# A graph layer with gathered messages: another node order in its first stage, ScalarE beside VectorE there, and seven own-row tiles made in the tail

**Trace summary.** One profiled execution on the slowest core, in us unless ns is written; L12 is line 12 of the kernel. 1 busy time (PEld: TensorE's weight loads), 2 busy tenths in 40 slices (PEclk: granted clock), 3 DMA queues, 4 the chain that ended last, 5 costly groups with the idle time before them and its releaser, 6 DMA issues.

```text
span 935.7 us, 30681 instructions
## 1 busy us (share of the span) xinstructions
PE 846.5 (90%) x12714; PEld 721.2 (77%) x12714; DVE 777.8 (83%) x1149; ACT 344.1 (37%) x421; POOL 690.1 (74%) x712
## 2 busy tenths in 40 slices
PE   4689999999999999999989999999989989989975
PEld 4568888888887777778778778778778878777754
DVE  7788888888888888879888878879888888888864
ACT  4533333333333333333333333333333333333333
POOL 4777777777777777777777777777777777777772
PEclk9899999999999999999999999999999999999997
DMA  5422222222222222222222222222222222222222
GB/s 161 115 67 66 66 66 65 66 68 67 66 66 68 68 68 67 69 66 68 65 69 66 70 66 67 67 69 67 67 67 67 68 69 65 68 66 70 64 55 71
DMA packets 66043, 65.93 MB, mean 70 GB/s; under 512 B 29735, under 2 KB 54300, under 8 KB 65870
## 3 DMA queue, kind: packets, MB, share of 16 engines
q0 software_dynamic: 22144, 45.40, 18.8%
q1 hardware_dynamic: 43172, 17.86, 6.9%
q10 hardware_dynamic: 554, 0.20, 0.1%
HBM read 60.13 MB, written 3.27 MB: 68 GB/s over the span
## 4 chain that ended last, share of the span: by engine, by line
POOL 71%; issue 23%; DVE 2%; PE 1%; DMA 1%; ACT 1%; ACTq 0%; DVEq 0%; POOLq 0%
POOL ring L304 71%; DVE norm L415 1%; DMA proj<-p_sb 0%; DVE stats L421 0%; DMA x_sb<-x 0%; PE ps L873 0%; ACT ps L405 0%; PE ps L839 0%; PE ps L718 0%; DMA ring<-proj,src_sb 0%; DVE norm L688 0%; DVE ps L693 0%; DVE mv L424 0%; DVE t_low L557 0%; ACT p_sb L354 0%
## 5 line engine op out<-in xcount | busy, mean ns | idle before, releaser
L304 POOL DMA_INDIRECT ring<-proj,src_sb x692 | 669.8, 968 | 213.3 <-issue 210.6
L743 PEld LDWEIGHTS ps<-p_parts,hot_t 128*128 128x128 bf16 x8550 | 489.0, 98 | 23.8 <-issue 1.0
L743 PE MATMUL ps<-p_parts,hot_t 128*128 128x128 bf16 x8550 | 498.1, 219 | 0.0
L754 PE MATMUL ps<-ring,ident 128*128 128x512 f32 x456 | 180.9, 520 | 56.0 <-DMA ring<-proj,src_sb 56.0
L481 DVE TENSOR_TENSOR hot_t<-ps,node_of 128x3200 bf16<-128x3200 int16 x113 | 206.1, 1824 | 3.8
L361 ACT ACTIVATE low_sb<-ps 128x896 f32<-128x896 f32 x114 | 104.6, 918 | 281.5 <-PE ps L754 281.5
L537 DVE TENSOR_TENSOR t_low<-ps,t_middle 128x896 bf16<-128x896 f32 x114 | 124.4, 1091 | 81.8 <-ACT t_middle L376 81.5
L754 PEld LDWEIGHTS ps<-ring,ident 128*128 128x128 f32 x456 | 78.4, 191 | 128.4 <-DMA ring<-proj,src_sb 63.7
L529 DVE TENSOR_TENSOR ps<-ps,low_sb 128x896 f32<-128x896 f32 x114 | 125.1, 1097 | 51.3 <-ACT low_sb L361 48.8
L372 ACT CAST t_high<-ps 128x896 bf16<-128x896 f32 x114 | 103.3, 906 | 143.9 <-DVE ps L529 139.1
L376 ACT CAST t_middle<-ps 128x896 bf16<-128x896 f32 x114 | 103.3, 906 | 133.0 <-DVE ps L533 133.0
(11 more groups left out here) (77 smaller groups left out, 336.5 us busy)
## 6 DMA issues: line engine op xcount, KB each, us to landing
ring<-proj,src_sb POOLq DMA_INDIRECT x692
e_raw<-edge_rows SPq DMA_DIRECT2D x116, 63.0 KB
src_all<-src_narrow SPq DMA_DIRECT2D x114, 32.0 KB
proj<-p_sb SPq DMA_DIRECT2D x5, 320.0 KB, 4.6
out<-norm SPq DMA_DIRECT2D x6, 256.0 KB
x_sb<-x SPq DMA_DIRECT2D x4, 320.0 KB, 4.5
w_raw<-w1b_rows SPq DMA_DIRECT2D x1, 441.0 KB
src_sb<-src_cols SPq DMA_DIRECT2D x1, 406.0 KB, 8.3
```

Source lines behind the costliest of these rows:

```text
L304: nc.gpsimd.indirect_dma_start(ring[:, s, t, :], None, proj, bass.IndirectOffsetOnAxis(ap=src_sb[:, g * TPG + t:g * TPG + t + 1], axis=0)) ...
L743: last = nc.tensor.matmul(z_ps[s][:, t * F:(t + 1) * F], hot_t[:, k % HOTS, c, :], p_parts[:, c, part, :], start=False, stop=False)
L754: last = nc.tensor.matmul(z_ps[s][:, lo:hi], ident[:, :], rows[:, lo:hi], start=False, stop=True)
```

**Old kernel.**

- median of 3 runs: 936.95 us
- profiled execution, its own time: 937.49 us
- its span: 935.7 us
- busy: PE, PEld: 846.5, 721.2 us
- busy: DVE, ACT, POOL: 777.8, 344.1, 690.1 us
- chain of waits, by engine: POOL 71%; issue 23%; DVE 2%; PE 1%; DMA 1%; ACT 1%
- last gather issue: starts at 910.4 us
- granted clock at 905 to 910, 910 to 915, 915 to 920, 920 to 925 us: 1.00, 0.80, 0.84, 0.68

**Computes.**

```python
# x (3125, 128), src and dst (103125,) with dst sorted, edge (103125, 3), all float32 / int32
h = relu(layernorm(x))                                   # over the 128 features, eps 1e-5
m = concatenate([h[src], edge], axis=1)                  # (103125, 131)
t = leaky_relu(m @ W1.T, 0.01)                           # (103125, 128)
s = segment_sum(t, dst, 3125)
deg = segment_sum(ones, dst, 3125)
h_N = s / maximum(deg, 1)[:, None]
out = x + relu(concatenate([h, h_N], axis=1) @ W2.T + b2)
```

**Modification.** For x and the table, a partition now holds 25 neighbouring nodes (125 partitions, the last three filled again from the first rows of x), so each transfer moves longer contiguous pieces: x comes in main parts on SyncE's queue and rests on ScalarE's. ScalarE normalizes two of a chunk's five tiles and VectorE three. The ids of the picked tiles are converted to int16 after the second chunk's statistics instead of the fourth's (the store of them is issued ahead of other loads), and two loads of destinations go behind the table stores. Copies of the table to p_sb are shared by ScalarE (chunks 0, 1) and VectorE (chunks 2 to 4); the first parts of p_parts are made from p_sb, and GpSimd no longer makes any of the rests. Since the output keeps the old order, h_t is reordered once (natural_columns, in groups 2 to 6, into the room of norm), x is loaded again in the old order at group 12, and own rows start at group 8: 18 tiles in the loop, 4 and 3 in the tail. The output steps start with the one of a single tile. The tail's counts beyond a window share one place in PSUM.

```diff
+ROWS = NODES // TILES
+assert ROWS * TILES == NODES and ROWS <= P
+MAIN = ROWS // 16 * 16
+FILL = P - ROWS
 TPC = 5
+BY_ACT = 2
 CHUNKS = TILES // TPC
 NPAD = TILES * P
 
...
-OWN_FROM = 2
+OWN_FROM = 8
+TURN_FROM = 2
+X_AGAIN = 12
+OWN_LATE = (4, 3)
...
-        count_ps = [ps[:, b, 2 * P:2 * P + WIN] for b in (7, 6)]
-        count_x = [ps[:, b, 2 * P + WIN:2 * P + 2 * WIN] for b in (7, 6)]
-        degree_cols = ps[:, 7, 4 * WIN:4 * WIN + TILES]
-        own_ps = ps[:, 6, 0:F]
+        count_ps = [ps[:, 7, 2 * P + n * WIN:2 * P + (n + 1) * WIN] for n in range(2)]
+        count_x = ps[:, 7, 3 * P:3 * P + WIN]
+        degree_cols = ps[:, 7, P:P + TILES]
+        own_ps = ps[:, 6, :]
...
+        ORDER = (OUT_STEPS - 1,) + tuple(range(OUT_STEPS - 1))
...
-        POOL_RESTS = 4
-        rest1 = [sem(f"rest1_{c}") for c in range(CHUNKS)]
-
-        def take_first_part(engine, c):
-            tiles = slice(c * TPC, (c + 1) * TPC)
-            engine.tensor_tensor(p_rest[:, tiles, :], p_sb[:, tiles, :], p_parts[:, tiles, 0, :], ALU.subtract).then_inc(rest1[c], 1)
+            return g - OWN_FROM if 0 <= g - OWN_FROM < OWN_LOOP else None
+
+        OWN_LOOP = TILES - sum(OWN_LATE)
+
+        def late_own(b):
+            lo = OWN_LOOP + sum(OWN_LATE[:b])
+            return lo, lo + OWN_LATE[b]
...
-        proj_rows = proj.rearrange("(t p) f -> p t f", p=P)
+        proj_rows = proj.rearrange("(p t) f -> p t f", t=TILES)
         out_rows = out[0:FULL * P, :].rearrange("(t p) f -> p t f", p=P)
+        x_again = x[0:FULL * P, :].rearrange("(t p) f -> p t f", p=P)
+        x_rows = x.rearrange("(p t) f -> p t f", t=TILES)
         pick_sources = src_narrow.rearrange("r (a e) -> (r a) e", a=2)
-        x_rows = x[0:FULL * P, :].rearrange("(t p) f -> p t f", p=P)
+
+        def x_part(c, lo, hi):
+            tiles = slice(c * TPC, (c + 1) * TPC)
+            return x_sb[lo:hi, tiles, :], x_rows[lo:hi, tiles, :]
...
             for c in range(CHUNKS):
-                t1 = min((c + 1) * TPC, FULL)
-                sp.dma_start(x_sb[:, c * TPC:t1, :], x_rows[:, c * TPC:t1, :]).then_inc(x_in[c], 16)
-            sp.wait_ge(rest_zero, 1)
-            sp.dma_start(x_sb[0:REST, FULL, :], x[FULL * P:NODES, :]).then_inc(x_in[CHUNKS - 1], 16)
-            sp.dma_start(last_i[:, :], src_last).then_inc(narrow_in, 16)
+                sp.dma_start(*x_part(c, 0, MAIN)).then_inc(x_in[c], 16)
             sp.dma_start(signs[:, :], split_signs).then_inc(signs_in, 16)
+            sp.wait_ge(narrowed, 1)
+            sp.dma_start(src_narrow, last_n[:, :]).then_inc(narrow_out, 16)
             sp.dma_start(w_raw[:, :], w1b_rows).then_inc(w1b_in, 16)
-            sp.dma_start(src_sb[:, :], src_cols).then_inc(src_in, 16)
             for s in range(2):
                 sp.dma_start(e_raw[:, s, :], edge_rows[s]).then_inc(edge_in[s], 16)
-            sp.dma_start(dst_g[:, :], dst_rows).then_inc(dstg_in, 16)
-            sp.dma_start(dst_i[:, :], dst_cols).then_inc(dst_in, 16)
-
-            sp.wait_ge(narrowed, 1)
-            sp.dma_start(src_narrow, last_n[:, :]).then_inc(narrow_out, 16)
+            sp.dma_start(src_sb[:, :], src_cols).then_inc(src_in, 16)
...
-                sp.wait_ge(proj_sb, c + 1)
+                sp.wait_ge(proj_sb[c], 1)
                 sp.dma_start(proj_rows[:, c * TPC:(c + 1) * TPC, :], p_sb[:, c * TPC:(c + 1) * TPC, :]).then_inc(proj_out, 16)
+            sp.dma_start(dst_g[:, :], dst_rows).then_inc(dstg_in, 16)
+            sp.dma_start(dst_i[:, :], dst_cols).then_inc(dst_in, 16)
...
+                if g == X_AGAIN:
+                    sp.wait_ge(proj_out, 16 * CHUNKS)
+                    sp.dma_start(x_sb[:, 0:FULL, :], x_again).then_inc(x_back, 16)
+                    sp.dma_start(x_sb[0:REST, FULL, :], x[FULL * P:NODES, :]).then_inc(x_back, 16)
...
-            for n in (1, 0, 3, 4, 2, 5, 6):
+            for n in (6, 1, 0, 3, 4, 2, 5):
...
-            for c in range(POOL_RESTS):
-                pool.wait_ge(turned, c + 1)
-                pool.wait_ge(proj_sb, c + 1)
-                pool.wait_ge(parts0, c + 1)
-                take_first_part(nc.gpsimd, c)
...
+            def load_x(c):
+                act.dma_start(*x_part(c, MAIN, ROWS)).then_inc(x_in[c], 16)
+
+            act.dma_start(last_i[:, :], src_last).then_inc(narrow_in, 16)
+            load_x(0)
+            act.dma_start(x_sb[ROWS:P, :, :], x_rows[0:FILL, :, :]).then_inc(fill_in, 16)
+            load_x(1)
             act.dma_start(w1a_sb[:, :], w1a).then_inc(w1_in, 16)
+            for c in range(2, CHUNKS):
+                load_x(c)
             act.wait_ge(early, 3)
...
+            def normalize(c):
+                act.wait_ge(shift_done, c + 1)
+                for t in range((c + 1) * TPC - BY_ACT, (c + 1) * TPC):
+                    nc.scalar.activation(norm[:, t, :], x_sb[:, t, :], ACT.Identity, bias=shift[:, t:t + 1],
+                                         scale=rstd[:, t:t + 1]).then_inc(norm_by_act, 1)
...
+            def keep_rows(c):
+                tiles = slice(c * TPC, (c + 1) * TPC)
+                act.wait_ge(proj_ps, c + 1)
+                nc.scalar.copy(p_sb[:, tiles, :], wide[2 + c % 2].rearrange("p (t f) -> p t f", f=F)).then_inc(proj_sb[c], 1)
+
+            def first_part(c):
+                tiles = slice(c * TPC, (c + 1) * TPC)
+                act.wait_ge(proj_sb[c], 1)
+                nc.scalar.copy(p_parts[:, tiles, 0, :], p_sb[:, tiles, :]).then_inc(parts0, 1)
+
+            normalize(0)
             transposed_relu(0)
             inverse_std(2)
+            normalize(1)
+            transposed_relu(1)
+            inverse_std(3)
+            normalize(2)
+            keep_rows(0)
+            transposed_relu(2)
+            inverse_std(4)
+            normalize(3)
+            keep_rows(1)
+            transposed_relu(3)
+            normalize(4)
+            transposed_relu(4)
             for c in range(CHUNKS):
-                if c + 1 < CHUNKS:
-                    transposed_relu(c + 1)
-                if c + 3 < CHUNKS:
-                    inverse_std(c + 3)
-
-                tiles = slice(c * TPC, (c + 1) * TPC)
-                projected = wide[2 + c % 2].rearrange("p (t f) -> p t f", f=F)
-                act.wait_ge(proj_ps, c + 1)
-                nc.scalar.copy(p_sb[:, tiles, :], projected).then_inc(proj_sb, 1)
-                nc.scalar.copy(p_parts[:, tiles, 0, :], projected).then_inc(parts0, 1)
+                first_part(c)
 
...
+            def keep_late_own(b):
+                lo, hi = late_own(b)
+                act.wait_ge(u_ps, OWN_LOOP + b + 1)
+                nc.scalar.copy(u_sb[:, lo:hi, :], own_ps[:, 0:(hi - lo) * F].rearrange("p (t f) -> p t f", f=F)).then_inc(u_done, 1)
+
+            def natural_columns(c):
+                if c == 0:
+                    act.wait_ge(parts2, CHUNKS)
+                ends = slice(c * P // CHUNKS, (c + 1) * P // CHUNKS)
+                columns_of = h_t[:, :].rearrange("f (t p) -> f p t", p=P)[:, ends, :]
+                nc.scalar.copy(h_n[:, :].rearrange("f (p t) -> f p t", t=TILES)[:, ends, :], columns_of).then_inc(h_natural, 1)
...
+                if 0 <= g - TURN_FROM < CHUNKS:
+                    natural_columns(g - TURN_FROM)
+            keep_late_own(0)
             end_low(1, LAST, LAST % 2, LAST_TILES)
+            keep_late_own(1)
...
-                for t in range(c * TPC, (c + 1) * TPC):
+                nc.vector.scalar_tensor_tensor(shift[:, tiles], mv[:, tiles, 0], -1.0, rstd[:, tiles],
+                                               ALU.mult, ALU.mult).then_inc(shift_done, 1)
+                for t in range(c * TPC, (c + 1) * TPC - BY_ACT):
                     nc.vector.tensor_scalar(norm[:, t, :], x_sb[:, t, :], mv[:, t, 0:1], rstd[:, t:t + 1],
                                             ALU.subtract, ALU.mult).then_inc(norm_done, 1)
 
+            dve.wait_ge(fill_in, 16)
             for c in range(CHUNKS):
-                dve.wait_ge(x_in[c], 32 if c == CHUNKS - 1 else 16)
+                dve.wait_ge(x_in[c], 32)
                 for t in range(c * TPC, (c + 1) * TPC):
                     nc.vector.bn_stats(stats[:, t, :], x_sb[:, t, :]).then_inc(stats_done, 1)
                 dve.wait_ge(stats_done, (c + 1) * TPC)
                 for t in range(c * TPC, (c + 1) * TPC):
                     last = nc.vector.bn_aggr(mv[:, t, :], stats[:, t, :])
...
+                if c == 1:
+                    dve.wait_ge(narrow_in, 16)
+                    nc.vector.tensor_scalar(last_n[:, :], last_i[:, :], ID_BASE, None, ALU.add).then_inc(narrowed, 1)
...
+            def keep_rows(c):
+                tiles = slice(c * TPC, (c + 1) * TPC)
+                dve.wait_ge(proj_ps, c + 1)
+                nc.vector.tensor_copy(p_sb[:, tiles, :], wide[2 + c % 2].rearrange("p (t f) -> p t f", f=F)).then_inc(proj_sb[c], 1)
...
             split_w(0)
+            keep_rows(2)
+            split_w(1)
```

(123 more changed lines are left out.)

10 lines of the change are left out of this document (2 added, 8 removed).

**Outcome.** Run time went up by 0.74%.

The changed kernel takes 941.77 us (median of 5, 941.15 to 949.98 us) beside 937.03 us before (median of 5): the ratio is 1.0074, with a 95% interval of 1.0049 to 1.01. On another chip, beside the experiments, it took 943.22 us (median of 4) against 936.55 us, a ratio of 1.0075, interval 1.0056 to 1.0093.

The account below looks back on a forecast made before the run. The prediction took descriptor making on GpSimd, for the gathers, to bound the kernel. From 936.95 us it subtracted 2.2 us at the start (1.7 + 1.0 - 0.5) and 0.8 us at the end: 933.9 us, range 931.4 to 936.2 us.

Parts of the forecast that it names:

- the start of the stream: First gather, after the last table store: forecast to start near 28.8 us instead of 31.02 us, 2.2 us saved.
- What bounds the kernel: Whole kernel: descriptor making on GpSimd bounds it; gathers are 71% of the chain of waits, "issue" time between them 23%.
- VectorE's saving in the first stage: Before the table: with two of five tiles on ScalarE, VectorE finishes normalizing near 18.5 us, not 21.4 us.
- 1.7 us of stretching: VectorE's normalizing of five tiles, 3.06 us beside GpSimd's subtractions: the 1.7 us goes once GpSimd no longer subtracts.
- coming in three transfers: Load of the first chunk of x: splitting it in three transfers may cost 0.5 us at the start.
- The last copy of the table: Last copy of p_sb, before the last table store: should end near 23.8 us, 1.7 us earlier.
- Stores of the table: Table stores before the first gather: 2.5 KB pieces instead of 512 B should land about 1 us quicker.
- The loop, taken as free: Middle: gathers wait for no buffer; the second load of x and the reordering of columns should fit in slack.
- The way named in the prediction: Group 12: x reload queues ahead of edge and source loads, holds VectorE, costs some 5 us, about 939 us; slower 0.06.
- The tail, taken as a gain: After the last gather: a warmer clock and the one-tile step first may give 0.8 us together.
- the step of a single tile first: Output steps at the end: starting with the one-tile step, with a warmer clock, may give 0.8 us.
- The warmer clock: Tail: own-row products fill TensorE's gaps, where its clock fell to 0.68; with the one-tile step first, 0.8 us.

**Why the prediction was wrong.**

**Main cause.** The step that failed is the start of the stream: the prediction let it begin when the last table store has landed, and put the work that VectorE has behind that point, four more rests among it, at nothing. In truth the largest and steadiest loss is there. The second gather starts at 37.41 us instead of 34.48 us (37.18 us in a second trace), although the first one starts 1.25 us earlier. GpSimd's first gather is held while VectorE runs its row of ten subtractions with both inputs in SBUF, which make the rests and third parts of the table (a rest is what is left of a value behind its first bf16 part). It ends 1.03 to 1.06 us behind the last of them, in every one of the ten traces taken, before the change and after it. With the five third-part subtractions left out, the first gather took 3.66 us instead of 7.33 us, the second started at 33.30 us, and the kernel took 939.74 us, where the changed one took 941.77 and 943.22 us in its two comparisons. So what sets the stream is the end of VectorE's chain, from the arrival of x to the last subtraction: 33.13 us before, 36.07 us after. The Trainium skill, in "SBUF — State Buffer", section "Who interferes with whom", says that a VectorE instruction with two SBUF inputs contends with a GpSimd instruction that reads SBUF, and that the pair of ports is an exclusive lock. The gather takes its ids from SBUF, and the offsets of 1.03 to 1.06 us agree with it.

That chain ends 2.94 us later, which is the sum of three terms: it starts 3.77 us later, is 3.86 us quicker up to the last normalization, and takes 3.03 us more from there on. First, it starts at 8.13 us instead of 4.36 us, as VectorE waits ahead of its first statistics for one transfer that fills three partitions with 12.8 KB each; this was issued at 1.68 us and landed 6.42 us later, among the main loads of x. Loading the filler rows chunk by chunk, and nothing else, brought the start to 6.08 us and the second gather to 35.61 us. The other 1.7 us of the late start were not tested. The Trainium skill, in "DMA: Bandwidth & Descriptors", section "Why a DMA increments its semaphore by 16 and not by 1", says that a transfer is spread over the largest number of engines up to 16 that divides the size of its outermost dimension on both sides, which is 3 for three partitions. No run here counts engines. Second, VectorE took over three copies of the table (0.82 us each) and four more rests (0.75 us each), all ahead of the third parts, so from its last normalization to its last subtraction it takes 14.76 us (21.31 to 36.07 us) instead of 11.73 us (21.40 to 33.13 us).

**What bounds the kernel: right, but with a wrong start.** That gathers on GpSimd set the pace, 1.25 us each, held. That the stream begins when the table has landed did not. The trace before already had a first gather of 3.15 us where the typical one takes 0.945 us, with VectorE's subtractions beside it; the prediction gives no account of that. It was the same hold, already there.

**VectorE's saving in the first stage: right in sign, undersized.** From first statistics to last normalization it took 13.2 us (8.13 to 21.31 us) instead of 17.0 us, 3.9 us less. The forecast end of 18.5 us allows 2.9 us; the terms named for it, 0.55 - 0.15 us in each of five chunks and 1.7 us of stretching, would have made 3.7 us. The end came at 21.31 us all the same, because the first chunk was given 0.5 us for coming in three transfers, and the late start cost 3.8 us. The last copy of the table, forecast for 23.8 us, ended at 26.46 us, 5.15 us behind the last normalization, where 5.3 us had been allowed.

**Stores of the table: undersized.** In 2.5 KB pieces the last one took 2.42 us of the chain instead of 4.62 us, 2.2 us less; 1 us had been expected of it. The first gather came 1.25 us earlier, not 2.2 us, and that gained nothing.

**The loop, taken as free: wrong by 1.4 us in the trace, little of it by the second load of x.** From the second gather to the last it took 877.33 us instead of 875.92 us. The gathers themselves make up 1.2 us of that (667.85 us for the 691 behind the first one, instead of 666.62 us), the pauses between them 0.2 us. Of the longer gathers 0.6 us lies in the first twenty: one took 1.28 us, beside VectorE's conversion of the destinations, and one 1.24 us, beside a comparison with two inputs in SBUF. The rest is no more than executions differ by: without the second load these 691 took 668.14 us, and in a second trace of the changed kernel 665.81 us. The second load of x, 1.5 MB at about 100 us, made a gather land after 5.82 us and put TensorE behind, so that 18 gathers waited for it, but only one of these waits was longer than the pause of 0.30 us that every gather makes, by 0.15 us. Over the seven traces with this load such waits ran between less than 0.1 and 1.6 us in all beyond that pause, in the three without it by nothing; from the gather numbered 20 to the one numbered 92 it took 92.9 to 94.3 us in those seven and 92.4 to 92.7 us in these three. Leaving it out of a kernel that loads the filler rows by chunk and makes all own tiles in the loop gave 938.25 us instead of 939.84 us, but their intervals against the kernel before overlap (1.0008 to 1.0034 and 1.0027 to 1.0052), and the two traces differ by 0.8 us at the second gather already; so its price in the end time is at most about 1.6 us and not resolved. The way named in the prediction, edge and source loads queued behind it and 5 us lost at once, is not what the traces show.

**The tail, taken as a gain: wrong in sign.** Of the two gains named, the step of a single tile first came true: from the end of TensorE's last product to the end of the kernel it took 6.9 to 7.2 us in the eight traces with the new order of output steps and 8.1 to 8.3 us in the two with the old one. No run changed the order alone. The warmer clock did not come: from 926.7 to 929.7 us, while the final products ran, the granted clock was 0.50. And the seven late own tiles don't only fill gaps. The last group's messages were ready at 923.41 us, and its sums began at 925.16 us, behind three own tiles. The first final product started 11.65 us behind the last gather's start instead of 9.73 us, and 11.76 us with the late own tiles alone put into the kernel before. Their price depends on the clock. In five traces of the changed kernel or its variants with late own tiles, TensorE's granted clock in the three microseconds behind the last gather's start was 0.91 or 1.00 (close to 2.4 GHz) in three and 0.50 (1.2 GHz) in two, and the tails with it were 25.5 to 28.4 us and 29.5 to 29.6 us. With all own tiles in the loop the tail was 24.0 to 24.2 us at 0.85 to 0.90 in two traces (where the filler rows also came by chunk) and 25.3 us at 0.50 in one, against 25.3 us at 0.93 before the change. No run tells what makes the clock fall earlier in one execution than in another. Late own tiles alone in the kernel before made the tail 27.92 us instead of 25.30 us and spread single executions over 7.3 us; their median effect, 1.0019 (0.9997 to 1.004), is not resolved.

**What adds up.** Filler rows by chunk and own tiles in the loop together took the kernel from 943.22 to 939.84 us on one chip, and leaving out the second load of x as well to 938.25 us, beside 936.55 us before. In the trace of this last kernel, 1.2 us longer than that of before, the second gather is 0.95 us late, the loop takes 1.6 us more and the tail 1.3 us less. Mending the fillers alone did not move the median (942.57 us), within a spread of 8 us that goes with the tail, so the worth of that one edit in the end time rests on the traces.

**What to carry to other kernels.**

When a stream of GpSimd gathers bounds a kernel, look at the length of its first instruction as well as at its start: if it is several times the typical one, find what VectorE runs beside it, and count VectorE's chain up to there as the start of the stream. A small transfer that everything waits for should not span all chunks and go out among bulk loads. Work put into an engine's gaps in a tail is free only if it ends before the next needed input at the lower clock too.

**What the runs showed of the hardware that was not expected.**

A gather whose neighbours take 0.945 us took 7.33 us beside VectorE's subtractions, yet VectorE's own subtractions ran at their usual length, 0.75 us each: GpSimd alone paid. In the loop it is the same on a small scale, before the change and after. 110 gathers of before and 104 of after took more than 1.00 us, 13.9 and 14.7 us more in all than at 0.945 us each. All but one of them began while VectorE was at an instruction with two inputs in SBUF, a comparison with the window's columns (0.62 us) or a split of edge features (0.34 us). Of the gathers that had begun first when such an instruction came (132 and 123) none took more than 0.96 us. The one exception ran beside the conversion of the destinations to int16 (0.57 us, 41.07 us in the changed kernel), which has one input: the gather took 1.28 us instead of 0.94 us. The comparison that reads the sources from PSUM (1.82 us, 36.24 us) ran beside a gather of 0.95 us and did not hold it. A transfer of 37.5 KB in three partitions landed after 6.42 us, while the first main chunk before the change, 320 KB, had landed after 3.61 us.
